# Four places instead of two for the 0/1 half matrices that TensorE reads

## The chip, the core and the metric

The kernel runs on one core of one Trainium2 chip. A core has five engines that run their own instruction lists side by side: TensorE (PE in the profile, with PEld for its weight loads), VectorE (DVE), ScalarE (ACT), GpSimd (POOL) and SyncE (SP), which here only issues DMAs. They meet by semaphores. Working memory is SBUF (128 partitions); matmuls write to PSUM (8 banks in each partition); tables and inputs lie in HBM and are moved by 16 DMA engines. The metric is the device time of one execution in microseconds, the median of several runs.

## The reference

A graph with 12500 nodes of 64 features and 400000 edges, sorted by destination. First an edge convolution with batch norm, then three attention layers with two heads of 32 channels:

```python
# layer 0, per edge, then a mean over each destination's edges
h = concat([x[dst], x[src] - x[dst]]);  m = h @ W.T + b
m = leaky(batchnorm(m) * gamma + beta, 0.3)
x = layernorm(x + segment_sum(m, dst) / max(count, 1))
# layers 1 to 3
xs = h @ Ws;  xd = h @ Wd
e = leaky_relu(sum(xs * a_s)[src] + sum(xd * a_d)[dst], 0.2)
alpha = softmax of e over the edges of one dst
h = segment_sum(xs[src] * alpha, dst) + b          # relu after layers 1 and 2
# at the end
out = layernorm(x + h)
```

## The kernel before

**Edges and slots.** Partition p holds 3125 consecutive edges. The kernel walks along them in 25 iterations of 125 edge columns (a column is one edge in each of the 128 partitions); an iteration has 5 slots of 25 columns. For each column the row of its source node (64 features, two attention terms, two more) must be brought from the table of 12544 rows.

**Two ways to bring a column.** Most columns are gathered by POOL: `gather` on line 562, one indirect DMA for 128 rows, to `rows`. The last columns of each slot (3, 3, 3, 3 and 2, so 14 of 125, `PE_COLS`) are made by PE in `pick_columns`, line 951: the table is kept in SBUF as three bf16 parts (`T3`, 98 blocks of 128 rows), and the column is the product of a 0/1 matrix with it. That matrix depends only on the edges, so it is made once, in the edge convolution's pass, stored in HBM as fp8 (`hot` for the compared columns, `hot_m` for the marked ones) and read again in each of the three layers. It is 12544 by 128 and is handled in two halves of 49 blocks, 128 partitions x 6272 bytes = 802816 bytes (784 KB in the profile) each.

**The attention pass (`gat_pass`, three times).** SP's `turn` loads the halves in order: for each of the 14 columns, half 0 into `ein` and half 1 into `z`, each after `held(hot_free[h], ...)`, which waits until PE has done with that place. `held` is the helper on line 335 that the profile names. Near the end of an iteration SP also loads the attention terms of the next (`load_alphas`). PE waits for `hot_loaded[h]`, runs 49 matmuls for each half into one of three PSUM banks (`picked`), and its last matmul of a half raises `hot_free[h]`. DVE, slot by slot, waits until a column is complete (by `hot_free[1]`), adds its three parts and writes it to `rows` (lines 1373 to 1377), which frees the bank (`pe_taken`). Then it waits for the slot's gathers (`gat_gathered`), computes logits, running maxima and a scan that sums over edges (lines 1380 to 1405), with exponentials on ACT, and at last writes the slot's next source ids (line 1406, `ring_ids`), by which POOL may gather for this slot of the next iteration. So POOL can be up to five slots ahead of DVE. ACT stores the sums of each slot.

**Between passes.** When the sums are stored POOL gathers the patch rows (`complete_first_rows`), nodes are fetched, normalised and projected, the new table is written to HBM, and ACT and DVE split it into `T3`; then the next pass begins.

**The buffers of the change.** `ein`, `z` and `z2` are 128 x 1600 f32. `z2` holds squares in the convolution's statistics pass and a buffer of its second pass. `keep_z` (128 x 125 x 26 bf16) holds a mask that PE turns into decays in that second pass (`decay`). Neither is used in the attention passes.

Of the kernel before, what the change touches and what calls it, by code (L numbers as in the profile page):

```python
# [20 lines left out]
P = 128  # L21
# [31 lines left out]
NPE = len(PE_COLS)  # L53
SOURCE = [("compared", sum(COMPARED[:b]) + i) if i < COMPARED[b] else ("marked", sum(MARKED[:b]) + i - COMPARED[b])
          for b in range(SLOTS) for i in range(BY_PE[b])]
NC, NM = sum(COMPARED), sum(MARKED)
COLUMN_BITS = 21
ONES_BITS = float(np.array([0x38383838], np.uint32).view(np.float32)[0])
TW = C + 2
HALF = NPP // 2  # L60
# [3 lines left out]
def build(nc, x, src, dst, W0, b0, gamma, beta, Ws, Wd, a_s, a_d, bias, out):  # L64
# [4 lines left out]
    with ctx:  # L69
# [147 lines left out]
        X4 = X[:, :].rearrange("p (h c j) -> p h c j", h=H, j=J1)  # L217
        S3 = S[:, :].rearrange("p (c j) -> p c j", j=J1)
        X3 = X[:, :].rearrange("p (c j) -> p c j", j=J1)
        hot_in = [t[:, :].bitcast(f8)[:, 0:HB].rearrange("p (i e) -> p i e", e=P) for t in (ein, z)]  # L220
        z3 = z[:, :].rearrange("p (c j) -> p c j", j=J)
        z23 = z2[:, :].rearrange("p (c j) -> p c j", j=J)
        ein_jc = ein[:, :].rearrange("p (j c) -> p j c", c=C)
# [37 lines left out]
        ids_turned, hid_loaded, hid_free = sem("ids_turned"), sem("hid_loaded"), sem("hid_free")  # L261
        hot_made = sem("hot_made")
        hot_stored = [sem(f"hot_stored{h}") for h in range(2)]
        hot_loaded = [sem(f"hot_loaded{h}") for h in range(2)]
        hot_free = [sem(f"hot_free{h}") for h in range(2)]
        pe_taken = sem("pe_taken")
        blanked, marks_ready, marked, ring_used = sem("blanked"), sem("marks_ready"), sem("marked"), sem("ring_used")
        split_loaded = [sem(f"split_loaded{k}") for k in range(2)]
# [62 lines left out]
        def _(sp):  # L331
# [29 lines left out]
            sp.sem_inc(gat_stored, 16)  # L361
            for h in range(2):
                sp.sem_inc(hot_stored[h], 16)
                sp.sem_inc(hot_free[h], 1)
                sp.sem_inc(split_free[h], 1)
            sp.sem_inc(pe_taken, len(picked))
            sp.sem_inc(alpha_free, 1)
# [140 lines left out]
            def gat_layer(L):  # L508
                write_table(1, (L + 1) * PAIRS)
                held(firsts_gathered, 16 * (L + 2))  # L510
                with nc.allow_non_contiguous_dma(reason="two values per partition"):
                    sp.dma_start(gatd_p[:, 0:1, :].rearrange("p a r -> p (a r)"), first_rows[:, C + 2:ROW]).then_inc(firsts_written, 16)
                held(firsts_written, 16 * (L + 2))
                with sp.Fori(0, PAIRS) as it:
                    for k in range(2):
                        held(split_free[k], L * PAIRS + it + 1)
                        sp.dma_start(node4[k], table_p[:, bass.ds((2 * it + k) * GN, GN), :]).then_inc(split_loaded[k], 16)

                def load_alphas(it):
                    held(alpha_free, L * ITER + it + 1)  # L520
                    sp.dma_start(alpha_raw[:, :, :], gatd_p[:, bass.ds(it * JI, JI), :]).then_inc(alpha_loaded, 16)

                def turn(it, last):
                    for n, (way, m) in enumerate(SOURCE):
                        for h in range(2):
                            held(hot_free[h], (L * ITER + it) * NPE + n + 1)
                            if way == "compared":
                                column = hot[bass.ds(2 * (it * NC + m) + h, 1), :, :].rearrange("a p n -> (a p) n")
                            else:
                                column = marked_columns[m][bass.ds(it, 1), :, h * (HB // 4):(h + 1) * (HB // 4)]\  # L530
                                    .rearrange("a p n -> (a p) n")
                            sp.dma_start((ein, z)[h][:, 0:HB // 4], column).then_inc(hot_loaded[h], 16)  # L532
                        if n == NPE - 3 and not last:
                            load_alphas(it + 1)

                load_alphas(0)
                with sp.Fori(0, ITER - 1) as it:
                    turn(it, False)
                turn(ITER - 1, True)
# [326 lines left out]
        def _(pe):  # L866
# [74 lines left out]
            def pick_columns(L, it):  # L941

                for n in range(NPE):
                    g = (L * ITER + it) * NPE + n
                    pe.wait_ge(pe_taken, g + 1 + (n < NPE % 3))
                    pe.sem_inc(pe_turn, 1)
                    for h in range(2):
                        pe.wait_ge(hot_loaded[h], 16 * (g + 1))
                        pe.sem_inc(pe_turn, 1)
                        for i in range(HALF):  # L950
                            last = nc.tensor.matmul(picked[n % 3].rearrange("p t r -> p (t r)"), hot_in[h][:, i, :],  # L951
                                                    T3[:, h * HALF + i, :], start=(h + i == 0), stop=(h == 1 and i == HALF - 1))
                        last.then_inc(hot_free[h], 1)

            with pe.Fori(0, LAYERS) as L:
                tails(L)
# [9 lines left out]
        def _(dve):  # L966
# [374 lines left out]
            def gat_pass(L):  # L1341
# [14 lines left out]
                with dve.Fori(0, ITER) as it:  # L1356

                    dve.drain()
                    dve.wait_ge(alpha_loaded, 16 * (L * ITER + it + 1))
                    v.tensor_copy(alpha_e[:, :, 0:1], alpha_e[:, :, JI:JI + 1])  # L1360
                    dve.drain()
                    for h in range(H):
                        last = v.tensor_tensor_scan(alpha_e[:, h, 1:JI + 1], keep[:, bass.ds(it * JI, JI)],
                                                    alpha_raw[:, :, h], alpha_e[:, h, 0:1], ALU.mult, ALU.add)
                    last.then_inc(alpha_free, 1)
                    dve.drain()
                    for b in range(SLOTS):
                        K = L * CHUNKS + it * SLOTS + b
                        for n in [n for n, (slot, _) in enumerate(PE_COLS) if slot == b]:
                            dve.wait_ge(hot_free[1], (L * ITER + it) * NPE + n + 2)  # L1370
                            dve.sem_inc(dve_turn, 1)
                            here = slot_rows[:, b, PE_COLS[n][1], 0:TW]
                            v.tensor_copy(low[n], picked[n % 3][:, 2, :])  # L1373
                            dve.drain()
                            v.tensor_tensor(low[n], picked[n % 3][:, 1, :], low[n], ALU.add)
                            dve.drain()
                            v.tensor_tensor(here, picked[n % 3][:, 0, :], low[n], ALU.add).then_inc(pe_taken, 1)
                        dve.drain()
                        dve.wait_ge(gat_gathered[b], (ONE_STEP - 16 * BY_PE[b]) * (L * ITER + it + 1))
                        v.tensor_tensor(logit0[:, :, :], slot_rows[:, b, :, C:C + 2].rearrange("p j h -> p h j"),  # L1380
                                        alpha_e[:, :, 1 + b * J:1 + (b + 1) * J], ALU.add)
                        dve.drain()
                        v.scalar_tensor_tensor(logit[:, :, :], logit0[:, :, :], SLOPE1, logit0[:, :, :], ALU.mult, ALU.max)
                        dve.wait_ge(rows_staged, CHUNKS + K + 2)
                        dve.sem_inc(dve_turn, 1)
                        v.tensor_scalar(mask[:, :], keep[:, bass.ds(it * JI + b * J, J)], BIG, BIG, ALU.mult, ALU.subtract)
                        v.tensor_copy(run_max[:, :, 0:1], run_max[:, :, J:J1])
                        v.tensor_copy(X3[:, :, 0:1], S3[:, :, J:J1])
                        dve.drain()
                        for h in range(H):  # L1390
                            v.tensor_tensor_scan(run_max[:, h, 1:J1], mask[:, :], logit[:, h, :], run_max[:, h, 0:1],
                                                 ALU.add, ALU.max)
                        dve.drain()
                        v.tensor_tensor(exps[:, 0, :, :], run_max[:, :, 0:J],
                                        mask[:, None, :].to_broadcast([P, H, J]), ALU.add)
                        v.tensor_tensor(exps[:, 1, :, :], logit[:, :, :], run_max[:, :, 1:J1], ALU.subtract)
                        dve.drain()
                        v.tensor_tensor(exps[:, 0, :, :], exps[:, 0, :, :], run_max[:, :, 1:J1], ALU.subtract)\  # L1398
                            .then_inc(exps_in, 1)
                        dve.wait_ge(weights_ready, K + 1)  # L1400
                        v.tensor_tensor(X4[:, :, 0:CH, 1:J1],  # L1401
                                        slot_rows[:, b, :, 0:C].rearrange("p j (h c) -> p h c j", h=H),
                                        wP[:, :, None, :].to_broadcast([P, H, CH, J]), ALU.mult)
                        dve.drain()
                        v.tensor_tensor_scan(S[:, :], FP, X[:, :], 0.0, ALU.mult, ALU.add).then_inc(gat_sum, 1)  # L1405
                        v.tensor_copy(ring_ids[:, b * J:(b + 1) * J], src_ids[:, bass.ds((it + 1) * JI + b * J, J)])\
                            .then_inc(slot_ready, 1)
# [73 lines left out]
```

## Time and profile before

| what | value |
|---|---|
| median of 3 runs | 17242.24 us (17204.76 to 17282.35) |
| the profiled execution | 17159.49 us, span 17157.7 us |
| PE busy | 9899.7 us, 58% of the span |
| DVE busy | 8419.5 us, 49% |
| ACT busy | 3635.8 us, 21% |
| POOL busy | 12507.9 us, 73% |
| mean DMA rate | 210 GB/s |
| mean granted clock of PE | 0.960 |

Busy time is a sum over a program with stages that have different limits, so it does not name the bound of any of them. The attention passes take the greater part of the span: the first begins at about 5580 us and the third ends at about 17000 us. In a page of the profile an engine's idle time is put down to what ended it (the releaser); `issue` means that the profile shows nothing that it waited for. POOL's indirect DMAs show as some 0.94 us of work each, with some 0.3 us between them. Tiles are named without their numbers, so that `z` in a row may be z or z2.

### The profile page before, as it was taken

To read this page: it belongs to the slowest core of one execution; us is meant where nothing else is said; L and a number is where in the kernel's file an instruction comes from. 1 tells how busy PE (TensorE), PEld (TensorE's weight loads), DVE (VectorE), ACT (ScalarE), POOL (GpSimd) and SP (SyncE) were. 2 spreads that over 40 slices of the span, in tenths; PEclk is the share of its full clock that TensorE was granted. 3 is DMA by queue.
4 is the path that set the end of the run, shared out by engine and by line. 5 is a ranking of instruction groups with operands and counts; after the bars stand their busy time and mean duration, and the time that the engine had idled before them with its cause. 6 is when DMAs were issued, how large, how long until landed. Compare 5 with 4: busy or idle time off the path is not lost. (4 is left out here: it accounts for less than half of the span.)

```text
span 17157.7 us, 279787 instructions
## 1 busy us (share of the span) xinstructions
PE 9899.7 (58%) x105124; PEld 9377.5 (55%) x105124; DVE 8419.5 (49%) x10877; ACT 3635.8 (21%) x3618; POOL 12507.9 (73%) x12808
## 2 busy tenths in 40 slices
PE   1000000000032788888885788888885688888885
PEld 1000000000011788888884788888885688888885
DVE  2698787887885333333332333333332333333334
ACT  0111111111384212111211111111111111111111
POOL 5777777777787777777775777777775777777775
PEclk9999999999999999999996899999997899999997
DMA  9566565665683666666663666666663566666664
GB/s 306 189 234 221 205 225 204 215 215 208 239 301 119 206 216 218 221 215 216 222 216 102 193 220 218 214 215 212 219 220 121 174 218 220 216 217 218 215 221 139
DMA packets 1000711, 3595.56 MB, mean 210 GB/s; under 512 B 290224, under 2 KB 316017, under 8 KB 999073
## 3 DMA queue, kind: packets, MB, share of 16 engines
q1 hardware_dynamic: 544272, 2829.58, 46.5%
q0 software_dynamic: 401440, 423.38, 11.4%
q10 hardware_dynamic: 54000, 326.42, 4.7%
q8 instruction: 976, 15.99, 0.4%
q14 instruction: 23, 0.19, 0.0%
HBM read 2349.40 MB, written 1229.02 MB: 209 GB/s over the span
## 5 line engine op out<-in xcount | busy, mean ns | idle before, releaser
L562 POOL DMA_INDIRECT rows<-table,ring_ids x11450 | 10813.6, 944 | 3688.6 <-issue 3443.4
L951 PE MATMUL banks<-T,ein 128*128 128x198 bf16 x51450 | 4799.6, 253 | 855.8 <-issue 322.9
L951 PEld LDWEIGHTS banks<-T,ein 128*128 128x128 fp8e4 x51450 | 4582.4, 99 | 997.6 <-issue 963.7
L951 PE MATMUL banks<-T,z 128*128 128x198 bf16 x51450 | 4704.5, 250 | 648.2 <-DMA z<-hot_m 407.2
L951 PEld LDWEIGHTS banks<-T,z 128*128 128x128 fp8e4 x51450 | 4487.3, 98 | 827.9 <-issue 814.1
L1373 DVE COPY sq<-banks 128x66 f32<-128x66 f32 x1050 | 237.0, 226 | 5544.0 <-PE banks L951 5465.6
L919 PE MATMUL banks<-stat,ones 128*128 128x128 f32 x2 | 0.8, 500 | 4437.7 <-DVEq L1185 4437.7
L919 PEld LDWEIGHTS banks<-stat,ones 128*128 128x128 f32 x2 | 0.5, 309 | 4438.0 <-DVEq L1185 4438.0
L1148 DVE TENSOR_TENSOR T<-banks,query 128x6272 fp8e4<-128x6272 f32 x300 | 1993.2, 6686 | 41.8 <-issue 41.8
L842 ACT ACTIVATE banks<-exps 128x825 f32<-128x825 f32 x750 | 618.4, 857 | 6022.1 <-DVE exps L1398 6022.1
L1401 DVE TENSOR_TENSOR X<-rows,banks 128x1600 f32<-128x1600 f32 x375 | 1139.0, 3037 | 756.0 <-ACT X L845 756.0
L1405 DVE TENSOR_TENSOR_SCAN S<-banks,X 128x1716 f32<-128x1716 f32 x375 | 1399.3, 3731 | 28.3
L850 ACT COPY stage_rows<-S 128x1650 f32<-128x1650 f32 x375 | 1245.0, 3320 | 0.0
L790 ACT ACTIVATE z<-z 128x1600 f32<-128x1600 f32 x125 | 192.1, 1537 | 2590.2 <-DVE z L1164 2590.2
L849 ACT COPY stage_rows<-run_max 128x50 f32<-128x50 f32 x375 | 89.2, 238 | 2647.2 <-DVE S L1405 2647.2
L562 POOL DMA_INDIRECT node_rows<-sums,end_ring x392 | 387.8, 989 | 129.1 <-issue 128.1
L1158 DVE TENSOR_TENSOR_SCAN banks<-banks,X 128x1664 f32<-128x1664 f32 x125 | 453.9, 3631 | 9.1
L928 PE MATMUL banks<-keep_z,ident_b 128*128 x250 | 145.1, 580 | 484.8 <-DVE S L1246 202.4
L1164 DVE TENSOR_TENSOR z<-rows,banks 128x1600 f32<-128x1600 f32 x125 | 373.1, 2984 | 27.6 <-issue 27.6
L892 PE MATMUL banks<-ident,hg 128*64 128x128 f32 x392 | 94.1, 418 | 490.9 <-DVE hg L1445 316.4
L565 POOL DMA_INDIRECT gat_dst<-tstage,start_ring x294 | 299.1, 1017 | 89.6 <-issue 88.7
L786 ACT COPY X<-ein 128x1600 f32<-128x1600 f32 x125 | 362.1, 2897 | 0.0
(258 smaller groups left out, 6103.5 us busy)
## 6 DMA issues: line engine op xcount, KB each, us to landing
ein<-hot_m SPq DMA_DIRECT2D x600, 784.0 KB
z<-hot_m SPq DMA_DIRECT2D x600, 784.0 KB
ein<-hot SPq DMA_DIRECT2D x450, 784.0 KB
z<-hot SPq DMA_DIRECT2D x450, 784.0 KB
sums<-stage_rows ACTq DMA_DIRECT2D x375, 850.0 KB
hot_m<-T SPq DMA_DIRECT2D x200, 1568.0 KB
hot<-T SPq DMA_DIRECT2D x300, 784.0 KB, 3.4
rows<-table,ring_ids POOLq DMA_INDIRECT x11450, 2.9
```

What stands on the lines that cost most here:

```text
L562: return pool.indirect_dma_start(out=out_, out_offset=None, in_=table_, in_offset=at(col))
L565: return pool.indirect_dma_start(out=table_, out_offset=at(col), in_=in_, in_offset=None)
L786: nc.scalar.copy(X3[:, 0:C, 1:J1], ein_jc.rearrange("p j c -> p c j")).then_inc(X_ready, 1)
L842: nc.scalar.activation(FP4[:, h, :, 1:J1], exps[:, 0, h, None, :].to_broadcast([P, CH + 1, J]), ACT.Exp)
L850: nc.scalar.copy(stage_rows[:, :, 0:SW], S3[:, :, 1:J1].rearrange("p c j -> p j c")).then_inc(rows_staged, 1)
L951: last = nc.tensor.matmul(picked[n % 3].rearrange("p t r -> p (t r)"), hot_in[h][:, i, :], T3[:, h * HALF + i, :], start=(h + i == 0), sto ...
L1148: v.tensor_tensor(made[h].bitcast(f8).rearrange("p (i e) -> p i e", e=P), ids_ps[:, None, :].to_broadcast([P, HALF, P]), query[:, 1 + h * ...
L1158: v.tensor_tensor_scan(SP_, FP[:, 0:C * J1], X[:, 0:C * J1], 0.0, ALU.mult, ALU.add)\
L1164: v.tensor_tensor(z3, slot_rows[:, b, :, 0:C].rearrange("p j c -> p c j"), SP3[:, :, 1:J1], ALU.add).then_inc(z_ready, 1)
L1373: v.tensor_copy(low[n], picked[n % 3][:, 2, :])
L1401: v.tensor_tensor(X4[:, :, 0:CH, 1:J1], slot_rows[:, b, :, 0:C].rearrange("p j (h c) -> p h c j", h=H), wP[:, :, None, :].to_broadcast([P, ...
L1405: v.tensor_tensor_scan(S[:, :], FP, X[:, :], 0.0, ALU.mult, ALU.add).then_inc(gat_sum, 1)
```

## The change

Each half now goes to one of four places in turn instead of two: half h of column n to place (2n + h) mod 4, where the places are `ein`, `z`, `z2` and `keep_z` seen as 128 x 1568 f32. `hot_loaded` and `hot_free` become four semaphores each, and the counts that SP, PE and DVE wait for follow from the use of a place: 7 uses an iteration (`ROUNDS`) instead of 14. A load into a place still waits until PE has done with the half that lies there; that half is now four back in the sequence, and was two back.

```diff
--- before.py
+++ after.py
@@ -55,6 +55,8 @@
           for b in range(SLOTS) for i in range(BY_PE[b])]
 NC, NM = sum(COMPARED), sum(MARKED)
 COLUMN_BITS = 21
+HOLDERS = 4
+ROUNDS = NPE * 2 // HOLDERS
 ONES_BITS = float(np.array([0x38383838], np.uint32).view(np.float32)[0])
 TW = C + 2
 HALF = NPP // 2
@@ -217,7 +219,8 @@
         X4 = X[:, :].rearrange("p (h c j) -> p h c j", h=H, j=J1)
         S3 = S[:, :].rearrange("p (c j) -> p c j", j=J1)
         X3 = X[:, :].rearrange("p (c j) -> p c j", j=J1)
-        hot_in = [t[:, :].bitcast(f8)[:, 0:HB].rearrange("p (i e) -> p i e", e=P) for t in (ein, z)]
+        holders = [t[:, 0:HB // 4] for t in (ein, z, z2, keep_z[:, :, :].rearrange("p c j -> p (c j)").bitcast(f32))]
+        hot_in = [t.bitcast(f8).rearrange("p (i e) -> p i e", e=P) for t in holders]
         z3 = z[:, :].rearrange("p (c j) -> p c j", j=J)
         z23 = z2[:, :].rearrange("p (c j) -> p c j", j=J)
         ein_jc = ein[:, :].rearrange("p (j c) -> p j c", c=C)
@@ -261,8 +264,8 @@
         ids_turned, hid_loaded, hid_free = sem("ids_turned"), sem("hid_loaded"), sem("hid_free")
         hot_made = sem("hot_made")
         hot_stored = [sem(f"hot_stored{h}") for h in range(2)]
-        hot_loaded = [sem(f"hot_loaded{h}") for h in range(2)]
-        hot_free = [sem(f"hot_free{h}") for h in range(2)]
+        hot_loaded = [sem(f"hot_loaded{k}") for k in range(HOLDERS)]
+        hot_free = [sem(f"hot_free{k}") for k in range(HOLDERS)]
         pe_taken = sem("pe_taken")
         blanked, marks_ready, marked, ring_used = sem("blanked"), sem("marks_ready"), sem("marked"), sem("ring_used")
         split_loaded = [sem(f"split_loaded{k}") for k in range(2)]
@@ -361,7 +364,8 @@
             sp.sem_inc(gat_stored, 16)
             for h in range(2):
                 sp.sem_inc(hot_stored[h], 16)
-                sp.sem_inc(hot_free[h], 1)
+                for k in range(h, HOLDERS, 2):
+                    sp.sem_inc(hot_free[k], 1)
                 sp.sem_inc(split_free[h], 1)
             sp.sem_inc(pe_taken, len(picked))
             sp.sem_inc(alpha_free, 1)
@@ -523,13 +527,14 @@
                 def turn(it, last):
                     for n, (way, m) in enumerate(SOURCE):
                         for h in range(2):
-                            held(hot_free[h], (L * ITER + it) * NPE + n + 1)
+                            k, uses = (2 * n + h) % HOLDERS, (L * ITER + it) * ROUNDS + (2 * n + h) // HOLDERS
+                            held(hot_free[k], uses + 1)
                             if way == "compared":
                                 column = hot[bass.ds(2 * (it * NC + m) + h, 1), :, :].rearrange("a p n -> (a p) n")
                             else:
                                 column = marked_columns[m][bass.ds(it, 1), :, h * (HB // 4):(h + 1) * (HB // 4)]\
                                     .rearrange("a p n -> (a p) n")
-                            sp.dma_start((ein, z)[h][:, 0:HB // 4], column).then_inc(hot_loaded[h], 16)
+                            sp.dma_start(holders[k], column).then_inc(hot_loaded[k], 16)
                         if n == NPE - 3 and not last:
                             load_alphas(it + 1)
 
@@ -945,12 +950,13 @@
                     pe.wait_ge(pe_taken, g + 1 + (n < NPE % 3))
                     pe.sem_inc(pe_turn, 1)
                     for h in range(2):
-                        pe.wait_ge(hot_loaded[h], 16 * (g + 1))
+                        k, uses = (2 * n + h) % HOLDERS, (L * ITER + it) * ROUNDS + (2 * n + h) // HOLDERS
+                        pe.wait_ge(hot_loaded[k], 16 * (uses + 1))
                         pe.sem_inc(pe_turn, 1)
                         for i in range(HALF):
-                            last = nc.tensor.matmul(picked[n % 3].rearrange("p t r -> p (t r)"), hot_in[h][:, i, :],
+                            last = nc.tensor.matmul(picked[n % 3].rearrange("p t r -> p (t r)"), hot_in[k][:, i, :],
                                                     T3[:, h * HALF + i, :], start=(h + i == 0), stop=(h == 1 and i == HALF - 1))
-                        last.then_inc(hot_free[h], 1)
+                        last.then_inc(hot_free[k], 1)
 
             with pe.Fori(0, LAYERS) as L:
                 tails(L)
@@ -1367,7 +1373,7 @@
                     for b in range(SLOTS):
                         K = L * CHUNKS + it * SLOTS + b
                         for n in [n for n, (slot, _) in enumerate(PE_COLS) if slot == b]:
-                            dve.wait_ge(hot_free[1], (L * ITER + it) * NPE + n + 2)
+                            dve.wait_ge(hot_free[(2 * n + 1) % HOLDERS], (L * ITER + it) * ROUNDS + (2 * n + 1) // HOLDERS + 2)
                             dve.sem_inc(dve_turn, 1)
                             here = slot_rows[:, b, PE_COLS[n][1], 0:TW]
                             v.tensor_copy(low[n], picked[n % 3][:, 2, :])
```

On PE, the matmuls of the first columns in the loop of `pick_columns`, before (one row for 49 matmuls of a half):

```order
L951 MATMUL banks<-T3,ein 128x198 x49
L951 MATMUL banks<-T3,z 128x198 x49
L945 REGISTER_ALU
L948 REGISTER_ALU
L951 MATMUL banks<-T3,ein 128x198 x49
L951 MATMUL banks<-T3,z 128x198 x49
```

And after the change, at the same place:

```order
L957 MATMUL banks<-T3,ein 128x198 x49
L957 MATMUL banks<-T3,z 128x198 x49
L950 REGISTER_ALU
L957 MATMUL banks<-T3,z2 128x198 x49
L957 MATMUL banks<-T3,keep_z 128x198 x49
L954 ISA
L957 MATMUL banks<-T3,ein 128x198 x49
L957 MATMUL banks<-T3,z 128x198 x49
```

The matmuls stand in the same order; every second column reads z2 and keep_z, and register and semaphore instructions between them differ. SP's loads follow the same sequence. POOL's and ACT's instructions are the same.

## Rows read from the trace of the kernel before

**Rows 1.** Waits of PE over the span: engine line <- releaser: us, times, longest us.

```profile
PE banks L951 <- DMA z<-hot_m: 407.2, 472, 2.7
...
PE banks L951 <- DMA ein<-hot_m: 236.9, 240, 3.1
PE banks L951 <- DMA z<-hot: 236.9, 289, 2.7
...
PE banks L951 <- DMA ein<-hot: 104.1, 147, 3.9
```

**Rows 2.** Waits of SP's DMA queue and of POOL over the span.

```profile
SPq L335 <- PE banks L951: 9234.1, 2044, 12.1
...
POOL rows L562 <- DVE ring_ids L1406: 213.8, 149, 6.3
```

**Rows 3.** PE's timeline: start us, us, engine, line, operation [idle before <- releaser].

```profile
7051.27 6.43 PE L951 MATMUL banks<-T,ein 128*128 128x198 bf16 x49 [4.70 <-issue]
...
7074.06 4.42 PE L951 MATMUL banks<-T,ein 128*128 128x198 bf16 x49 [1.56 <-DMA ein<-hot_m]
7078.31 4.42 PE L951 MATMUL banks<-T,z 128*128 128x198 bf16 x49
7083.30 4.42 PE L951 MATMUL banks<-T,ein 128*128 128x198 bf16 x49 [0.57 <-DMA ein<-hot]
```

**Rows 4.** POOL by line, each pass: xcount | busy us, mean ns | idle before.

```profile
L562 POOL DMA_INDIRECT rows<-table,ring_ids x2775 | 2621.5, 945 | 893.5 <-issue 830.6 <-DVE ring_ids L1406 62.9
...
L562 POOL DMA_INDIRECT rows<-table,ring_ids x2775 | 2620.9, 944 | 913.4 <-issue 829.3 <-DVE ring_ids L1406 84.1
...
L562 POOL DMA_INDIRECT rows<-table,ring_ids x2775 | 2620.6, 944 | 899.2 <-issue 832.4 <-DVE ring_ids L1406 66.8
```

**Rows 5.** POOL's timeline at the end of each pass.

```profile
9202.66 0.94 POOL L562 DMA_INDIRECT patch<-sums,patch_ids  x1 [109.20 <-DMA sums<-stage_rows]
...
13107.95 0.94 POOL L562 DMA_INDIRECT patch<-sums,patch_ids  x1 [109.55 <-DMA sums<-stage_rows]
...
16996.72 0.94 POOL L562 DMA_INDIRECT patch<-sums,patch_ids  x1 [107.55 <-issue]
```

**Rows 6.** Line 1360, once an iteration, each pass: count, duration ns, first and last start.

```profile
L1360 DVE COPY alpha_e<-alpha_e x25: 168/169/360, 5621.7 to 9055.2; 128x2 f32<-128x2 f32 x25
...
L1360 DVE COPY alpha_e<-alpha_e x25: 168/169/256, 9508.8 to 12960.2; 128x2 f32<-128x2 f32 x25
...
L1360 DVE COPY alpha_e<-alpha_e x25: 168/169/260, 13414.1 to 16851.4; 128x2 f32<-128x2 f32 x25
```

**Rows 7.** Engines by stretch, loop's turn: us, busy us by engine, PEclk, DMA share, GB/s.

```profile
7051.00:7055.00 4.00, 3.73 (x23) 3.45 (x24) 2.94 (x1) 1.02 (x3) 3.09 (x4) 0.50 0.21 53
```

**Rows 8.** Timelines of POOL and PE at the first pass's start.

```profile
5578.67 0.96 POOL L562 DMA_INDIRECT rows<-table,ring_ids  x1 [0.30 <-issue]
...
5622.38 5.81 PE L951 MATMUL banks<-T,ein 128*128 128x198 bf16 x49 [59.14 <-DVE T L1354]
```

**Rows 9.** DMA issues of the page: engine, operation, count, median us to landing.

```profile
rows<-table,ring_ids POOLq DMA_INDIRECT x11450, 2.9
```

**Rows 10.** DVE's timeline at the first step of the last slot, first pass.

```profile
9183.42 0.24 DVE L1380 TENSOR_TENSOR logit<-rows,alpha_e 128x50 f32<-128x50 f32 x1 [0.17 <-issue]
```

**Rows 11.** Engines by stretch, in a load and behind it.

```profile
7006.00:7007.00 1.00, 1.00 (x14) 1.00 (x12) 1.00 (x1) 0.00 (x0) 0.70 (x2) 1.00 0.91 345
...
7008.00:7009.00 1.00, 1.00 (x14) 1.00 (x12) 0.92 (x2) 0.00 (x0) 0.94 (x1) 1.00 0.28 68
```

**Rows 12.** The zero fills: the stretch, and POOL's gathers in it by line.

```profile
0.00:429.00 429.00, 74.66 (x324) 61.62 (x324) 88.98 (x136) 37.54 (x104) 244.25 (x255) 1.00 0.90 306
...
L562 POOL DMA_INDIRECT rows<-table,ring_ids x125 | 118.0, 944 | 38.1 <-issue 38.1
```

## The prediction

> **What bounds the kernel now.** I began with who waits for whom. In the graph attention passes TensorE (PE) stands still before its matmuls on line 951 for 407.2 + 236.9 + 236.9 + 104.1 = 985.1 us in 1148 waits, each time for a DMA into ein or z [rows 1]. SP, which issues these DMAs, waits 9234.1 us for the same matmuls [rows 2]: with two places a half can be fetched only when PE has finished with the half that lies there, so during a load PE has one other half to work on. The timeline of PE shows it: a half takes 4.25 us from start to start where the next one has landed (7074.06 to 7078.31), and now and then 0.57 us more where it has not [rows 3].
>
> The second view is POOL's, because the slots that PE does not fill are filled by POOL's gathers, and both work side by side all the time. In each of the three passes POOL issues 2775 gathers of table rows in some 2621 us, with some 830 us between them that belong to the issuing itself; only 62.9, 84.1 and 66.8 us are waits for VectorE's (DVE's) new ids on line 1406 [rows 4]. So POOL too is hardly ever idle: it is the second bound, a few per cent behind the first.
>
> The third view is the end of each pass. After its last gather POOL waits 109.20, 109.55 and 107.55 us before it may gather the patch rows [rows 5]. DVE is that far behind: POOL has run some four slots ahead, as far as its ring of five slots lets it, and PE and DVE then work off what is left. So the pass is as long as PE's columns take, and the iterations say how long that is: (9055.2 - 5621.7)/24 = 143.1, (12960.2 - 9508.8)/24 = 143.8 and (16851.4 - 13414.1)/24 = 143.2 us, 143.4 in the mean [rows 6].
>
> **What the change removes.** A half may now be fetched when PE has finished the half four places back instead of two, so a load has three halves' time (3 x 4.25 = 12.8 us) in place of one to land in. Of the 143.4 us of an iteration 985.1/75 = 13.1 are waits for loads; without them 130.2 are left. Worked out from below: 28 halves x 4.25 = 119.0, and once an iteration, where the loop turns, an idle time of 4.70 and a first half of 6.43 instead of 4.42, 6.7 together [rows 3], make 125.7. The 6.7 stay: that idle time is not a wait for a load, and the granted clock is 0.50 behind it (the lower level, 1.2 GHz) [rows 7]. So PE needs 125.7 to 130.2 us for an iteration.
>
> **What is late next.** POOL. An iteration has 111 gathers. A gather takes 2621.5/2775 = 0.9447 us, and the issuing ahead of it (830.6 + 829.3 + 832.4)/(3 x 2775 - 149) = 0.3048 us, where 149 is the count of those that waited for DVE [rows 2, 4]; 111 x 1.249 = 138.7 us. That is above either value for PE, so PE gets in front of POOL, and the cover for what PE still loses is 138.7 - 130.2 = 8.5 us an iteration at least. PE begins a pass 5622.38 - 5578.67 = 43.7 us after POOL [rows 8] and makes up 8.5 to 13 us an iteration, so it has caught up after three to six of the 25. From there the three columns of a slot are ready before POOL's gathers of that slot, DVE waits for POOL, and PE waits for DVE to empty its three PSUM banks. Such a wait may be followed by a slow half as in [rows 7], about 2 us; five of them an iteration make 10 us on the 125.7, still under 138.7.
>
> **The sum.** A pass of POOL without waits for DVE is 2621.5 + 2775 x 0.3048 = 3467.3 us in the first layer, against 2621.5 + 893.5 = 3515.0 now: 47.7 us gone. In the same way 67.6 in the second (913.4 - 845.8) and 53.1 in the third (899.2 - 846.1); 168.4 together [rows 4]. The tail shrinks to what one slot needs: a gather lands 2.9 us after its issue [rows 9], about 2.0 after POOL is done with it; from DVE's first step of the last slot to the patch gather it is 9202.66 - 9183.42 = 19.2 us [rows 5, 10], which is chain and store, and stays. So 21.2 in place of 109.20, 109.55 and 107.55: 88.0 + 88.3 + 86.3 = 262.6 us. Both together are 431; I keep 6 for a few waits left over, and take 425. The profiled execution took 17159.5 us (span 17157.7), so it would take 16734. The three runs without a profile have a median 83 us above that execution; I leave these 83 us as they are: 17242 - 425 = 16817, written as 16815.
>
> **What I cost at nothing, and its cover.** The two new places hold nothing that is still wanted in these passes: squares and decays are read for the last time before the first pass, so no wait arises there. At the start of a pass SP issues four loads instead of two, and then waits for the same event, one column later in its list. Behind each of these waits stands SP's next load, and near the end of an iteration the load of the alphas; that one is held until DVE has read the old ones, which it does at the iteration's start, so asking one column earlier holds up nothing. DVE waits for the end of a column by another semaphore, but for the same matmul. The order on the engines stays, a few register instructions aside.
>
> What no row shows is two to four halves in flight at once. From below: a load at full speed moves 345 GB/s, and in between the DMA engines are busy for 0.28 of the time [rows 11]; POOL's pace asks for 28 x 802816 bytes in 138.7 us, 162 GB/s. If the loads fill the gaps, nothing is left of the waits, and by the sum above even 8.5 us an iteration may remain at no cost. From above: if they hinder each other so much that every wait stays, nothing is won. I take the lower end, since 162 is less than half of 345 and the engines are idle between loads now; the upper end is a rival.
>
> **The rivals.** *Loads in flight slow each other (gain, but a smaller one).* PE stays the bound if more than 8.5 of the 13.1 us remain. With 10.5 remaining an iteration is 140.8, 2.6 less than now, 25 x 2.6 = 65 us a pass, 195 in all: 17047. For it: sums are stored at the same time, and some waits reach 3.9 us [rows 1]. Against it: the gaps of [rows 11].
>
> *No change.* The waits would be for the stream of loads itself and not for a place: a load would start sooner and land no sooner. Then 143.4 stay, and the time is 17242. The row between loads (0.28 busy, 68 GB/s) speaks against it [rows 11]. The Trainium skill has a rule of this kind in "DMA: Bandwidth & Descriptors", Rules for kernel authors: two transfers on the 16 engines serialize, and splitting them buys nothing. By that rule four halves in flight would take four times one half's moving time; the trace agrees only in so far as one load already fills the engines, and what the change can use is the time in which they are not filled.
>
> *Slower: gathers held back.* With up to four halves queued, each gather's rows wait among them, and if that reaches back to the issue, POOL's 1.249 us grow. POOL is the bound after the change, so every nanosecond counts 2775 times a pass. A pass is 3515.0 + 109.2 = 3624 us now [rows 4, 5]; the gain is used up at (3624 - 21.2)/2775 = 1.298 us a gather, 4% more than now. At 8% more, 1.349, a pass is 3765, some 135 to 140 longer, +405 in all: 17650. For it: the gathers share the 16 engines with the loads. Against it: in the stretch in which whole arrays are filled with zeros, with the DMA engines at 0.90 and 306 GB/s, 125 gathers took 944 ns each, as everywhere [rows 12]. The Trainium skill says in "DMA: Bandwidth & Descriptors", Queues, rings and completion order, that each DMA engine goes round the queues that have work, packet by packet. By it a gather would land later by a few load packets and its issue would not change; a later landing only adds to the 21.2 us of the tail, as long as it stays under DVE's slack in a slot.
>
> **How the numbers follow.** The forecast, POOL as the bound, gets 0.80; loads that slow each other 0.08; no change 0.06; gathers held back 0.06. Faster by over 0.5%, about what a measurement of this kernel can tell from no change, is 0.80 + 0.08 = 0.88; within it 0.06; slower 0.06. The range begins at 16690: 16734 if the runs lose their 83 us, which may be waits for loads themselves, and 44 less for the 6 us kept and some 13 a tail. It ends at 17080, a little above the first rival, which leaves the last two out.
>
> **What would show it.** Right: PE's waits for DMAs on line 951's successor fall from 985 us to under 200; POOL's waits for ring ids to some 10 us; the wait before the patch gather to 20 to 25 us; the iterations take 138.7 us; DVE waits for gathers, and PE for DVE. Wrong in the step on loads if the waits for DMAs stay above 8.5 us an iteration; wrong in the step on POOL if a gather and the time ahead of it are no longer 1.249 us; wrong in the tail if the patch gather comes more than 40 us after the last gather though PE has caught up.

## The result, and the profile after

The changed kernel takes 16731.85 us in the median (16731.57 to 16733.49, 4 runs), the kernel before, run beside it, 17234.58 us (17204.76 to 17282.35): a ratio of 0.9706, with a 95% interval of 0.9683 to 0.9729. That is faster by 2.9%. The forecast was 16815 us. The profiled execution of the changed kernel took 16731.78 us with a span of 16730.0 us; the span before was 17157.7 us, so the trace has 427.7 us less. The medians of the runs differ by 502.7 us; the 75 us between the two figures are taken up below.

First the longest list of TensorE's waits on the matmuls' line in the kernel after (engine, line, releaser: us in total, times, longest us):

```profile
PE banks L957 <- DVE rows L1383: 960.7, 270, 12.8
```

And VectorE's longest list in the same kernel:

```profile
DVE logit L1386 <- DMA rows<-table,ring_ids: 4558.1, 333, 16.8
```

In [rows 1] there were 985.1 us of waits for DMAs into ein and z; now the list has no wait of line 957 for a DMA at all. PE stands still almost as long as before (960.7 us), but it waits for VectorE to empty a PSUM bank, and VectorE waits for the gathers. PE is ahead, and its idle time costs nothing any more: the 15th column below is put into it.

Next POOL by line, one row for each pass (xcount | busy us, mean ns | idle before and what ended it), to be laid beside [rows 4]:

```profile
L567 POOL DMA_INDIRECT rows<-table,ring_ids x2775 | 2620.2, 944 | 845.8 <-issue 841.8 <-DVE ring_ids L1412 4.0
...
L567 POOL DMA_INDIRECT rows<-table,ring_ids x2775 | 2620.4, 944 | 845.7 <-issue 843.0 <-DVE ring_ids L1412 2.7
...
L567 POOL DMA_INDIRECT rows<-table,ring_ids x2775 | 2620.0, 944 | 845.8 <-issue 843.0 <-DVE ring_ids L1412 2.7
```

The gathers cost what they cost before (944 ns), but the idle time ahead of them is 845.8, 845.7 and 845.8 us instead of 893.5, 913.4 and 899.2. What is still put down to DVE, 9.4 us in 31 waits, are the usual 0.3 us of issuing. POOL now runs through each pass without a stop, (2620.2 + 845.8)/25 = 138.6 us an iteration.

And POOL's timeline at the end of the passes, which answers [rows 5]:

```profile
9070.42 0.94 POOL L567 DMA_INDIRECT patch<-sums,patch_ids  x1 [20.59 <-DMA sums<-stage_rows]
...
12819.98 0.94 POOL L567 DMA_INDIRECT patch<-sums,patch_ids  x1 [20.96 <-DMA sums<-stage_rows]
...
16568.66 0.94 POOL L567 DMA_INDIRECT patch<-sums,patch_ids  x1 [20.51 <-issue]
```

The tail is 20.6, 21.0 and 20.5 us, against 109.20, 109.55 and 107.55. Together the passes lost (893.5 - 845.8) + (913.4 - 845.7) + (899.2 - 845.8) = 168.8 us of POOL's stops and 88.6 + 88.6 + 87.0 = 264.2 us of tails; with 2.4 us that the gathers themselves take less, 435.4 in all. 427.7 are left of it in the span, so 7.7 us are lost outside the passes; what takes them is not shown.

How a load now lies beside the matmuls is seen in SP's and PE's timelines, shortly after an iteration's start (start us, us, engine, line, operation):

```profile
6547.92 0.33 SPq L537 DMA_DIRECT2D ein<-hot_m  x1
6552.16 0.33 SPq L537 DMA_DIRECT2D z<-hot_m  x1
6556.45 0.33 SPq L537 DMA_DIRECT2D z<-hot  x1
6560.70 0.33 SPq L537 DMA_DIRECT2D keep_z<-hot  x1
```

```profile
6540.70 6.97 PE L957 MATMUL banks<-T,ein 128*128 128x198 bf16 x49 [11.32 <-DVE rows L1383]
6547.51 8.68 PE L957 MATMUL banks<-T,z 128*128 128x198 bf16 x98
6556.03 4.42 PE L957 MATMUL banks<-T,keep_z 128*128 128x198 bf16 x49
6560.29 4.42 PE L957 MATMUL banks<-T,ein 128*128 128x198 bf16 x49
```

SP issues one load for each half that PE finishes, every 4.25 us, and PE runs half after half without a gap. (A row with x98 is z and z2, whose names the trace writes alike.) The load into ein that is issued at 6547.92 is used at 6560.29, 12.4 us later. So four loads are not started at once here: one is issued in the time of each half, three halves ahead of its use.

### The profile page after: what moved, and what is told of

It is laid out like the page before. It is cut to its first block and busy times, and to the rows that moved or that the text cites. A ratio compares the mean times of both kernels' runs of the same rounds, so it can differ in the third digit from the quotient of the medians.

```text
span 16730.0 us, 278214 instructions
## 1 busy us (share of the span) xinstructions
PE 9710.6 (58%) x105124; PEld 9407.3 (56%) x105124; DVE 8393.1 (50%) x10877; ACT 3635.8 (22%) x3618; POOL 12506.3 (75%) x12808
## 3 DMA queue, kind: packets, MB, share of 16 engines
q0 software_dynamic: 401440, 423.38, 12.8%
## 5 line engine op out<-in xcount | busy, mean ns | idle before, releaser
L957 PE MATMUL banks<-T,z 128*128 128x198 bf16 x51450 | 4635.5, 250 | 229.7 <-DVE rows L1383 228.1
L957 PE MATMUL banks<-T,ein 128*128 128x198 bf16 x25725 | 2460.8, 257 | 955.7 <-DVE rows L1383 732.6
L957 PEld LDWEIGHTS banks<-T,ein 128*128 128x128 fp8e4 x25725 | 2345.8, 101 | 1021.5 <-issue 994.9
L924 PE MATMUL banks<-stat,ones 128*128 128x128 f32 x2 | 0.8, 501 | 4442.4 <-DVEq L1191 4442.4
L1386 DVE TENSOR_TENSOR logit<-rows,alpha_e 128x50 f32<-128x50 f32 x375 | 91.5, 244 | 4564.0 <-DMA rows<-table,ring_ids 4558.1
L957 PE MATMUL banks<-T,keep_z 128*128 128x198 bf16 x25725 | 2322.7, 249 | 0.0
L957 PEld LDWEIGHTS banks<-T,keep_z 128*128 128x128 fp8e4 x25725 | 2241.9, 97 | 0.0
L1411 DVE TENSOR_TENSOR_SCAN S<-banks,X 128x1716 f32<-128x1716 f32 x375 | 1399.3, 3732 | 31.7 <-issue 5.3
```

## The experiments

Two theories stood against each other at first. *Landing time*: before the change a load had one half of PE (4.25 us) to land in and needed somewhat more (the loads issued at 7009.42, 7013.67 and 7018.43 us were used 4.43, 4.66 and 5.71 us later); PE with these waits was the bound of the passes, and behind it came POOL's gathers. *Places or streams*: the time hangs on the number of places as such, or on the stream of loads, and loads that are in flight together hinder each other. The rival in which gathers are held back needs no run: they take 944 ns before and after. The last of the three loads just named, in SP's and in PE's timeline before the change:

```profile
7018.43 0.33 SPq L532 DMA_DIRECT2D z<-hot_m  x1
7024.14 4.42 PE L951 MATMUL banks<-T,z 128*128 128x198 bf16 x49 [1.39 <-DMA z<-hot_m]
```

In the diffs below, lines that only follow from those shown are left out and marked by three dots.

**Three places.** The halves go round three places, with a list for the order:

```diff
-HOLDERS = 4
-ROUNDS = NPE * 2 // HOLDERS
+PLACE = [s % 3 for s in range(2 * NPE - 1)] + [1]
+USE = [PLACE[:s].count(k) for s, k in enumerate(PLACE)]
+HOLDERS = max(PLACE) + 1
...
```

> Three places (ein, z, z2) in turn instead of four. If what counts is the time that a load has to land, three places give it two halves of PE, 2 x 4.25 = 8.5 us, which is more than the landings seen before the change: PE waits for DMAs under 150 us in all, an iteration is 137.4 us as with four, 16730 to 16770 us. If every place counts, half of the 985 us of waits come back (6.5 us an iteration); PE then needs 136.7 of POOL's 138.7 us, the time is 16730 to 16800 and only the waits tell the two apart. If three were as bad as two: 17160 to 17240.

Measured: 16733.32 us (16730.22 to 16735.28), a ratio of 0.9725 (0.9708 to 0.9741) to the kernel before in the same runs (17212.44 us). PE has one list of waits for a DMA on the matmuls' line, the second of these rows; the first are its waits for DVE:

```profile
PE banks L960 <- DVE rows L1387: 899.2, 216, 13.0
...
PE banks L960 <- DMA z<-hot_m: 44.9, 75, 0.9
```

44.9 us in 75 waits, one an iteration, where the order of the places turns over and the iteration's last load goes to the place that was used two halves earlier. Two halves' time is enough for a load to land; the fourth place adds nothing here.

**Two places, half of the bytes.** The kernel before in its sequence, but each load brings half a half (and `ein` and `z` are filled with zeros once, ahead of the first pass):

```diff
+PLACE = [s % 2 for s in range(2 * NPE)]
...
-                            sp.dma_start(holders[k], column).then_inc(hot_loaded[k], 16)
+                            sp.dma_start(holders[k][:, 0:HB // 8], column[:, 0:HB // 8]).then_inc(hot_loaded[k], 16)
...
```

> Two places as before, but each load brings half of its bytes (so PE multiplies with a matrix that is half zeros or old values: part of the computation is left out). If the kernel before waits for the landing of loads and for nothing else, a load that lands some 1 to 1.2 us earlier takes most of the 985 us of waits away and POOL becomes the bound: 16735 to 16850 us, the wait before the patch gather 20 to 40 us. If it is the number of places as such, or the loop, nothing changes: 17160 to 17240.

Measured: 16729.62 us (16726.71 to 16732.33), the time of four places without a third or fourth place. PE's waits for DMAs:

```profile
PE banks L960 <- DMA z<-hot_m: 53.2, 58, 3.5
PE banks L960 <- DMA ein<-hot_m: 50.9, 81, 1.9
...
PE banks L960 <- DMA z<-hot: 30.5, 33, 2.8
...
PE banks L960 <- DMA ein<-hot: 7.6, 19, 2.3
```

142.2 us instead of 985.1. So it was not the number of places as such: the waits go when a load lands sooner, by a margin that half of the bytes makes up. Half of the bytes also takes half of the stream away, so this run alone does not tell the landing time from the stream; the run of four places and 25 gathers fewer does, in which all bytes are moved.

**Two places, 25 gathers fewer an iteration.** Five in each slot of the passes are left out (`left_out` is 5 there):

```diff
+PLACE = [s % 2 for s in range(2 * NPE)]
...
-                    for j in range(J - by_pe[b]):
+                    for j in range(J - by_pe[b] - left_out):
...
```

> Two places, and five gathers fewer in each slot of the attention passes (25 of 111 an iteration; those columns keep old rows, part of the computation is left out). If PE with its loads was the bound, POOL's 31 us an iteration less change nothing: 143 us an iteration, 17100 to 17240 us, and the runs lie as far apart as those of the kernel before (some 80 us). If POOL was the bound too, it falls by over 1%, under 17070.

Measured: 17195.29 us (17152.94 to 17228.5, 10 runs), a ratio of 0.9992 (0.9980 to 1.0003): 31 us an iteration less for POOL, and no difference that can be measured. The time that POOL gained is now spent waiting for DVE, 2546.2 us in place of 213.8:

```profile
POOL rows L569 <- DVE ring_ids L1416: 2546.2, 290, 14.8
```

That shows that PE with its loads was the bound of the passes before, and POOL was not.

**Four places, 25 gathers fewer.** The same edit on the changed kernel.

> Four places, and the same 25 gathers fewer an iteration (part of the computation is left out). POOL then needs 86 x 1.249 = 107 us, so PE is the bound again, with four loads in flight at full pace. If loads in flight do not hinder each other, an iteration is 125.7 to 130.2 us, a pass some 44 + 25 x 128 + 22 = 3266 instead of 3487, and the time 15950 to 16250 us, with PE waiting less than 100 us for DMAs. If they do hinder each other, PE's waits for DMAs come back with several hundred us and the time stays above 16400.

Measured: 15711.59 us (15689.43 to 15719.02), below the expected 15950 to 16250, as PE needs less than was taken from the prediction (the next section says where). PE has no waits for DMAs, and the list of its waits on the matmuls' line is this, beside one wait at the start of each pass:

```profile
PE banks L957 <- issue: 205.4, 72, 3.5
```

and DVE's line 1366, once an iteration of the first pass (count, durations in ns, first and last start), says how long an iteration takes:

```profile
L1366 DVE COPY alpha_e<-alpha_e x25: 168/170/322, 5625.8 to 8592.0; 128x2 f32<-128x2 f32 x25
```

(8592.0 - 5625.8)/24 = 123.6 us: PE's own pace with loads that never keep it waiting, while they move 28 x 802816 bytes in 123.6 us, 182 GB/s. So if loads hinder each other at this rate, it is by less than their head start covers, and with PE as the bound the two further places are worth (17195 - 15712)/75 = 19.8 us an iteration, three times what the changed kernel can use.

**Four places, five gathers fewer.** One in each slot, to see whether the pace of POOL is what the changed kernel runs by.

> Four places, and one gather fewer in each slot of the attention passes (5 of 111 an iteration; part of the computation is left out). With four places PE needs 123.6 us an iteration (the run with 25 gathers fewer). If POOL's gathers are the bound, an iteration loses 5 x 1.249 = 6.2 us and the time 75 x 6.2 = 468: 16264 us, with runs that lie within 10 us of each other. If something else holds the iteration at 137.4 us, nothing changes: 16732.

Measured: 16263.52 us (16261.15 to 16295.4), a ratio of 0.9446 (0.9431 to 0.9460). It was forecast as 16264. Three of the four runs lie within 4 us; the profiled one is 32 us above the median, which misses the expected 10 us between runs, and in its first pass a gather takes 947 ns. The bound after the change is POOL, gather by gather.

**A 15th column for PE.** If POOL is the bound and PE has 15 us an iteration to spare, a column should move from the one to the other. 30 halves go round three places evenly; the column is a compared one in the last slot, and its halves are stored in an array for each column (the lines that index it, and those that count the uses of a place, follow).

```diff
-COMPARED = (2, 1, 1, 1, 1)
+COMPARED = (2, 1, 1, 1, 2)
...
+PLACE = [s % 3 for s in range(2 * NPE)]
...
-        hot = dram("hot", (ITER * NC * 2, P, HB // 4))
+        hot = [dram(f"hot{n}", (ITER * 2, P, HB // 4)) for n in range(NC)]
...
```

> The whole computation with a 15th column an iteration on PE (one more compared column, in the last slot), in three places in turn. PE needs 15 x 8.52 and the turn of the loop, some 132 us, POOL 110 x 1.249 = 137.4 in place of 138.7. If POOL is the bound, a pass loses 25 x 1.249 = 31 us, 94 in all; the compared column costs DVE 2 x 6.7 us an iteration in the convolution's first pass, which is hidden if POOL is the bound there too: 16640 us. If DVE is the bound there, up to 25 x 13.4 = 335 us come on top: 16970. If PE's waits come back with three places: over 16732.

Measured: 16649.83 us (16647.75 to 16651.67, 5 runs), a ratio of 0.9670 (0.9657 to 0.9683) to the kernel before. Against the changed kernel, which was not run beside it, that is 82 us less. POOL in the first pass:

```profile
L569 POOL DMA_INDIRECT rows<-table,ring_ids x2750 | 2596.2, 944 | 838.1 <-issue 835.7 <-DVE ring_ids L1416 2.4
```

2596.2 + 838.1 = 3434.3 against 3466.0 us: 31.7 a pass, 95 in three. The 13 us that are missing in the total are spent before the passes: PE's first column starts at 5640.97 us here and at 5627.98 in the changed kernel.

```profile
5640.97 6.12 PE L960 MATMUL banks<-T,ein 128*128 128x198 bf16 x49 [59.18 <-DVE T L1363]
```

The added comparison is therefore nearly hidden in the convolution's pass.

**The 15th column as a marked one.** `MARKED = (1, 2, 2, 2, 2)` in place of the longer `COMPARED`, and the rest as above without the list of arrays.

> The same, but the 15th column is a marked one. The passes lose the same 94 us; the convolution's first pass has one more scatter of POOL an iteration, 25 x 1.28 = 32 us if POOL is its bound, and one more fill: 16670 us. If the mark costs nothing there, 16640.

Measured: 16664.06 us (16661.48 to 16668.18), a ratio of 0.9678 (0.9665 to 0.9692), close to the 16670 of a scatter that is paid in full. PE's one long wait, for the statistics at the end of the convolution's first pass, is 4442.4 us in the changed kernel, 4457.7 with the compared column and 4477.1 with the marked one; that pass is 35 us longer with the mark. The compared column is the better one by 14 us.

## Why the prediction was right, and where it was not

- *The bound before.* The prediction read the passes as PE's, with POOL a few per cent behind, although POOL is busy all the time. Two places with 25 gathers fewer (17195 against 17212 us) and with half of the bytes (16730 us) show both halves of that.
- *What the change removes.* 985.1 us of waits were to fall under 200; none are left. How a load gains time to land was right: three halves ahead instead of one.
- *What is late next.* 138.7 us an iteration for POOL were forecast and 138.6 measured. By the row that gave 143.4 before, DVE's, an iteration is (8924.6 - 5627.3)/24 = 137.4 us, a little less, as DVE begins a pass some 43 us behind POOL and makes most of that up within it. Five gathers fewer took 468 us off, as the gather's price says. PE was to catch up after three to six iterations; it did after four: in its timeline the first wait for DVE of the first pass stands ahead of the fifth iteration's first half.

```profile
6126.47 5.93 PE L957 MATMUL banks<-T,ein 128*128 128x198 bf16 x49 [8.67 <-DVE rows L1383]
```

- *The sum.* POOL's stops 168.4 us forecast, 168.8 measured; tails 262.6 forecast, 264.2 measured. (The third layer's 846.1 should have been 845.8, as in the second.) Against the profiled execution the forecast was 16734 us, and 16731.78 was measured. That these two are so close is in part luck: 6 us were kept for waits left over, of which there were none, and 7.7 were lost outside the passes, which the sum put at nothing.
- *Where the prediction missed: the 83 us between the runs and the profiled execution.* They were left as they were, and 16817 instead of 16734 came out of that step. After the change nothing is left of this term. The kernel before ran from 17204.76 to 17282.35 us, with 17159.5 in the profile; two places with fewer gathers took 17152.94 in the profile and 17175.6 to 17228.5 without. After the change all runs lie between 16731.57 and 16733.49 us, with three places between 16730.22 and 16735.28, the profiled ones among them. The extra time does not simply go with the waits for loads: four places with 25 gathers fewer wait for no load, and their runs without a profile lie 18 to 30 us above the 15689.43 of the profile. What the three kernels with the extra time share is that PE bounds their passes. Why they take longer without a profile stays open: no trace shows such a run.
- *PE's need: 125.7 to 130.2 us was too high at both ends.* It is 123.6 by DVE's row, and 123.1 by PE's own starts (first halves at 6609.06 and 7101.49 us, four iterations apart). The lower end has the turn of the loop mis-sized, which was taken as fixed at 6.7 us: 28 halves of 4.26 us are 119.3, and some 4 are left for the turn. The idle time of PE there was 322.9 us in 72 turns before the change and 316.2 with two places and fewer gathers, and is 205.4 with four places and the same gathers. So 1.5 us of it did hang on the places, though the profile puts all of it down to issue.
- *The upper end took the waits for what the list says they cost.* In [rows 3] a half starts 4.25 us after the one before where nothing is waited for, and 7083.30 - 7078.31 = 4.99 us after it where a wait of 0.57 is listed. That is 0.74 more, and not the 0.57 that the prediction read: two halves that follow each other overlap by 0.17 us in the timeline, and a wait takes this too. In 1148 waits it is 195 us, 2.6 an iteration. Halves that last longer than 4.42 us made 3.0 us an iteration before and make 0.9 with four places and fewer gathers, summed over PE's timeline. With the turn these two make up nearly all of the 6.6 us between 130.2 and 123.6. Neither miss touched the time, as they only make PE's lead larger.
- *What PE's waits for DVE would cost* was put at five slow halves of about 2 us an iteration. The waits themselves are 960.7/75 = 12.8 us, about two thirds of it in one wait of 9 to 13 us at the turn, as at 6540.70. Behind that one the half is slow (6.97 us); behind a short one it need not be: after a wait of 2.16 us, at 6571.13, it took 4.42. A slot of three columns takes PE 3 x 8.52 = 25.6 us and POOL 22 x 1.249 = 27.5; the last slot has two columns (17.0) and 23 gathers (28.7). So 11.7 of the 19.3 us by which PE is faster over the five slots come from the last one, and most of PE's lead is spent in one piece.
- *The rivals.* Loads that slow each other, and loads that land no sooner, fall with the run of four places and 25 gathers fewer: no wait for a DMA at 123.6 us an iteration. The Trainium skill's rule in "DMA: Bandwidth & Descriptors", Rules for kernel authors, is that two transfers to disjoint partition halves serialize, as both use the same 16 DMA engines. The trace does not disagree: no load is made faster here, each starts 12.4 us ahead of its use. The Trainium skill advises in the same section to issue a DMA early and to wait for it late; that is what the trace shows with its 12.4 us. Gathers held back falls with the 944 ns after the change.

## What to carry to other kernels

With two places a load has only one step of the engine to land in; where landing takes a little longer than the step, a third place is worth all of it, and a fourth may add nothing. Before a stall is removed, the next bound's own pace (here 111 gathers of 1.249 us) tells what can be won: the gain in the passes was 435.4/75 = 5.8 us an iteration, the lag at the end of a pass included, though the waits in the list were 13.1 and the removed bound as such was worth 19.8. Once the bound has moved, work can follow it: a 15th column on the engine that now waits brought 82 us more.

## What the runs showed of the hardware

PE's granted clock after the one long wait an iteration stands at its lower level, 1.2 GHz, in the changed kernel too (stretch in us, length, busy us of PE, PEld, DVE, ACT and POOL, granted clock, DMA share, GB/s):

```profile
6540.70:6544.70 4.00, 4.00 (x25) 3.66 (x26) 0.27 (x2) 2.43 (x1) 2.84 (x3) 0.50 0.30 86
6544.70:6548.70 4.00, 4.00 (x40) 3.87 (x39) 0.00 (x0) 0.00 (x0) 3.07 (x4) 0.82 0.58 188
```

It ran 25 matmuls in the first 4 us and 40 in the next, and the half took 6.97 us instead of 4.42. The mean granted clock of the span fell from 0.960 to 0.948 while the kernel became faster: a lower mean clock can mean that an engine has time to spare. With four places and 25 gathers fewer, where PE is the bound again, it is 0.969.

What had not been expected is how steady a program is that runs by POOL's gathers: four runs within 2 us of 16732, where the kernel before spreads over 78 us. It is not so in every run: with five gathers fewer one of four lies 32 us above the median.
